# The four sums of weight blocks by adding DMAs from SBUF to SBUF, with signs moved and new orders

## The edit

VectorE's make_t is gone. GpSimd issues for each half of T1 to T4 a DMA that adds one raw block to another in SBUF; since a DMA adds, signs are moved: S1 becomes A21 - A22, S4 adds, the rank columns of the second sample are added instead of subtracted (differ_a is now add_a), and sums of chain b subtract. T1 to T4 have a semaphore for each half. ScalarE and VectorE take up the tables and some other work in a new order. Left out below are the renamed semaphore and function and the same sign in sum_piece.

```diff
@@ -257,7 +257,8 @@
             for p in {"B11": ["P5"], "B12": ["P5", "P7"], "B22": ["P5", "P7", "P6"]}[name]:
                 eng.wait_ge(table_hi[p], 2)
                 eng.wait_ge(table_lo[p], 2)
-            eng.wait_ge(t_ready["T4" if name == "B22" else "T2"], 2)
+            for h in range(2):
+                eng.wait_ge(t_ready["T4" if name == "B22" else "T2"][h], 16)
 
         def u_index(name, g):
             return u_seq.index((g, name))
@@ -301,7 +302,7 @@
 
         def wait_table_source(eng, p, h):
             if p in TABLE_SUM:
-                eng.wait_ge(t_ready[TABLE_SUM[p]], h + 1)
+                eng.wait_ge(t_ready[TABLE_SUM[p]][h], 16)
             elif TABLE_SOURCE[p] in m_biased:
                 eng.wait_ge(m_biased[TABLE_SOURCE[p]], pieces(p)[h][1])
             else:
@@ -439,10 +440,10 @@
                     nc.gpsimd.tensor_tensor(tile, tile, ident[:, :], ALU.add).then_inc(m_biased[name], 1)
 
             def make_sum(name, g):
-                one, two, op, to = {"S1": ("A21", "A22", ALU.add, s_sum[:, 0, :]),
+                one, two, op, to = {"S1": ("A21", "A22", ALU.subtract, s_sum[:, 0, :]),
                                     "S2": ("S1", "A11", ALU.subtract, s_sum[:, 1, :]),
                                     "S3": ("A11", "A21", ALU.subtract, x_block("A21")),
-                                    "S4": ("A12", "S2", ALU.subtract, s_sum[:, 1, :])}[name]
+                                    "S4": ("A12", "S2", ALU.add, s_sum[:, 1, :])}[name]
                 ins = []
                 for part in (one, two):
                     if part in BLOCKS_X:
@@ -462,6 +463,25 @@
                 if name == "S3":
                     pool.wait_ge(sum_ready["S1"], turn(g))
                 nc.gpsimd.tensor_tensor(to, ins[0], ins[1], op).then_inc(sum_ready[name], 1)
+
+            def make_t(name, h):
+
+                at, other = {"T1": ("B11", "B12"), "T3": ("B12", "B22"), "T2": ("B22", "B11"), "T4": ("B21", "B22")}[name]
+                if name == "T1":
+                    pool.wait_ge(m_biased["B12"], HK * (h + 1))
+                elif name == "T3":
+                    pool.wait_ge(m_landed["B22"][h], 16)
+                    pool.wait_ge(t_ready["T1"][h], 16)
+                elif name == "T2":
+                    pool.wait_ge(t_ready["T1"][h], 16)
+                    pool.wait_ge(t_ready["T3"][h], 16)
+                else:
+                    pool.wait_ge(m_biased["B21"], HK * (h + 1))
+                    pool.wait_ge(t_ready["T2"][h], 16)
+
+                pool.wait_ge(table_hi[TABLE_OF[at]], parts_up_to(TABLE_OF[at], h * HK + HK - 1))
+                pool.wait_ge(table_lo[TABLE_OF[at]], parts_up_to(TABLE_OF[at], h * HK + HK - 1))
+                nc.gpsimd.dma_start(m_block(at, h), m_block(other, h), accum_op=ALU.add).then_inc(t_ready[name][h], 16)
 
             nc.gpsimd.memset(ident[:, :], 0.0).then_inc(ident_ready, 1)
             pool.wait_ge(ident_ready, 1)
@@ -479,15 +499,23 @@
             gather_b(0, 0)
             gather_b(1, 0)
             gather_a(1)
+            for h in range(2):
+                make_t("T1", h)
             gather_g(1)
+            for h in range(2):
+                make_t("T3", h)
             bias_g(1)
             gather_b(0, 1)
+            for h in range(2):
+                make_t("T2", h)
             gather_b(1, 1)
             gather_g(2)
             gather_a(2)
+            for h in range(2):
+                make_t("T4", h)
             make_sum("S1", 2)
             make_sum("S2", 2)
-            differ_a(2)
+            add_a(2)
             bias_g(2)
             make_sum("S3", 2)
             make_sum("S4", 2)
@@ -653,41 +681,40 @@
                 split_left(5)
                 fill_stack(1, 0)
                 split_u("C12", 0)
-                split_table("P5")
                 split_b(1, 0)
                 copy_z("C11", 0)
                 split_left(6)
                 split_g(1)
-                split_table("P7", (0,))
                 copy_z("C21", 0)
+                split_table("P5", (0,))
                 split_u("C22", 0)
                 split_left(7)
-                split_table("P7", (1,))
+                split_table("P5", (1,))
 
             def second_pair():
                 split_first_quads(0)
                 copy_z("C12", 0)
-                split_table("P6", (0,))
                 split_first_quads(1)
                 split_u("C11", 1)
                 split_r(0, 1)
                 copy_z("C22", 0)
-                split_table("P6", (1,))
+                split_table("P7")
                 split_b(0, 1)
                 split_left(8)
                 fill_stack(0, 1)
                 split_r(1, 1)
                 split_u("C21", 1)
-                split_quads(0, 2)
                 split_b(1, 1)
                 split_left(9)
                 copy_z("C11", 1)
                 fill_stack(1, 1)
-                split_g(2)
                 split_u("C12", 1)
+                split_quads(0, 2)
                 split_left(10)
+                split_table("P6")
                 copy_z("C21", 1)
                 split_left(11)
+                split_g(2)
                 split_table("P4")
                 split_quads(1, 2)
                 split_u("C22", 1)
@@ -757,25 +784,6 @@
                                             left_hi[:, n % LEFT_RING, :, :].rearrange("p k c -> p (k c)"), ALU.subtract)\
                       .then_inc(left_lo_ready[p], 1)
 
-            def make_t(name, h):
-                one, two, at = {"T1": ("B12", "B11", "B11"), "T3": ("B22", "B12", "B12"),
-                                "T2": ("B22", "B11", "B22"), "T4": ("B21", "B22", "B21")}[name]
-
-                if name == "T1":
-                    dve.wait_ge(m_biased["B12"], HK * (h + 1))
-                elif name == "T3":
-                    dve.wait_ge(m_landed["B22"][h], 16)
-                    dve.wait_ge(t_ready["T1"], h + 1)
-                elif name == "T2":
-                    dve.wait_ge(t_ready["T1"], h + 1)
-                    dve.wait_ge(t_ready["T3"], h + 1)
-                else:
-                    dve.wait_ge(t_ready["T2"], h + 1)
-
-                dve.wait_ge(table_hi[TABLE_OF[at]], parts_up_to(TABLE_OF[at], h * HK + HK - 1))
-                dve.wait_ge(table_lo[TABLE_OF[at]], parts_up_to(TABLE_OF[at], h * HK + HK - 1))
-                nc.vector.tensor_tensor(m_block(at, h), m_block(one, h), m_block(two, h), ALU.subtract).then_inc(t_ready[name], 1)
-
             def split_table(p, h):
                 wait_table_source(dve, p, h)
                 dve.wait_ge(table_hi[p], h + 1)
@@ -801,7 +809,8 @@
 
                     dve.wait_ge(u2_ready if name == "C12" else u3_ready, turn(g))
                 ready = {"U2": u2_ready, "U3": u3_ready}.get(name) or c_summed[name]
-                nc.vector.tensor_tensor(by_piece(chain[:, to, :]), acc_data(n), by_piece(chain[:, other, :]), ALU.add)\
+                nc.vector.tensor_tensor(by_piece(chain[:, to, :]), acc_data(n), by_piece(chain[:, other, :]),
+                                        ALU.subtract if n == "b" else ALU.add)\
                   .then_inc(ready, 1)
 
             def split_u(name, g):
@@ -910,57 +919,49 @@
                 split_u("C11", 0)
                 split_r(0, 0)
                 split_table("B12", 1)
-                make_t("T1", 0)
                 split_table("P3", 0)
+                fill_stack(0, 0)
                 sum_r(0)
                 split_table("P3", 1)
-                fill_stack(0, 0)
                 split_r(1, 0)
-                make_t("T1", 1)
                 split_u("C21", 0)
                 split_b(0, 0)
                 split_left(4)
                 split_quads(0, 1)
                 fill_stack(1, 0)
-                make_t("T3", 0)
+                split_left(5)
                 split_u("C12", 0)
                 split_b(1, 0)
-                split_left(5)
+                split_left(6)
+                split_g(1)
                 split_table("P5", 0)
-                split_left(6)
-                make_t("T3", 1)
+                split_u("C22", 0)
+                split_left(7)
                 split_table("P5", 1)
-                split_u("C22", 0)
-                make_t("T2", 0)
-                split_left(7)
-                make_t("T2", 1)
 
             def second_pair():
                 split_first_quads(0)
-                split_g(1)
-                split_table("P7", 0)
-                split_table("P7", 1)
                 split_first_quads(1)
-                split_table("P6", 0)
                 split_u("C11", 1)
                 split_r(0, 1)
+                split_table("P7", 0)
                 split_b(0, 1)
-                split_table("P6", 1)
+                split_table("P7", 1)
                 fill_stack(0, 1)
                 split_left(8)
                 sum_r(1)
                 split_r(1, 1)
                 split_u("C21", 1)
-                make_t("T4", 0)
```

(27 more changed lines are left out.)

## What the kernel has to compute

```python
# x (128, 128, 1024) float32; subjects and adapter_idx (128,) int32
w = weights[subjects]                                  # (128, 128, 128)
x = x + jnp.einsum('bct,bcd->bdt', x, w)               # first layer, residual
H = jnp.einsum('btd,od->bto', x, W)                    # W (1024, 1024)
xa = jnp.einsum('btd,brd->btr', x, A[adapter_idx])     # rank 16
delta = jnp.einsum('btr,bor->bto', xa, Bm[adapter_idx]) * scalings[adapter_idx][:, None, None]
out = x + H + delta
```

## Baseline

| what | value |
|---|---|
| time, median of 3 runs | 229.48 us (227.99 to 233.31) |
| profiled execution: own time, span of its slowest core (core 2) | 230.24 us, 228.2 us |
| spans and mean granted clock of cores 0 to 7 | 227.2, 224.0, 228.2, 223.5, 225.4, 223.1, 225.7, 224.1 us; 0.996, 1.000, 0.986, 1.000, 0.998, 0.996, 1.000, 1.000 |
| busy on core 2 | TensorE 216.0 us (95%), weight load 206.6, VectorE 154.8 (68%), ScalarE 113.4 (50%), GpSimd 109.3 (48%) |
| chain that ended last, share of the span by engine | PE 87%, DMA 5%, issue 2%, DVE 2%, ACT 1%, POOL 1% |
| granted TensorE clock in 40 slices of 5.7 us | 9999979999999999999999999999999999999997 |
| DMA | 31.79 MB, 139 GB/s on average over the span |

### One profiled run, no edit

One profiled execution on the slowest core, in us unless ns is written; L12 is line 12 of the kernel. 1 busy time (PEld: TensorE's weight loads), 2 busy tenths in 40 slices (PEclk: granted clock), 3 DMA queues, 4 the chain that ended last, 5 costly groups with the idle time before them and its releaser, 6 DMA issues.

```text
span 228.2 us, 4653 instructions; the slowest of 8 cores (223.1 to 228.2 us)
## 1 busy us (share of the span) xinstructions
PE 216.0 (95%) x1621; PEld 206.6 (91%) x1621; DVE 154.8 (68%) x247; ACT 113.4 (50%) x214; POOL 109.3 (48%) x100
## 2 busy tenths in 40 slices
PE   7789889998999999999999999999999999999990
PEld 7789779998999999999999999999999999999880
DVE  3476896999999367775689449753876558842850
ACT  4454648654636545353565544562745347434251
POOL 3545874328947609471945464573647194100000
PEclk9999979999999999999999999999999999999997
DMA  6999821473011880198207850467117810440113
GB/s 140 282 307 326 231 90 34 153 289 115 23 49 52 225 277 2 17 205 297 84 3 200 174 195 35 115 163 277 46 17 205 328 52 3 172 150 2 46 46 141
DMA packets 14438, 31.79 MB, mean 139 GB/s; under 512 B 2128, under 2 KB 2128, under 8 KB 14416
## 3 DMA queue, kind: packets, MB, share of 16 engines
q1 hardware_dynamic: 10944, 20.98, 27.4%
q0 software_dynamic: 3328, 10.50, 17.9%
q10 hardware_dynamic: 144, 0.02, 0.1%
HBM read 23.09 MB, written 8.39 MB: 138 GB/s over the span
## 4 chain that ended last, share of the span: by engine, by line
PE 87%; DMA 5%; issue 2%; DVE 2%; ACT 1%; POOL 1%; ACTq 0%; DVEq 0%
PE acc_a L1054 28%; PE acc_c L1054 22%; PE acc_b L1054 20%; PE z_ps L1188 10%; DMA m_raw<-wt 3%; PE z_ps L1195 3%; DMA ids<-tokens 1%; PE acc_b L1033 1%; PE acc_a L1168 1%; PE acc_c L1168 1%; PE acc_c L1063 1%; POOL a_raw L393 1%; DVE m_lo L784 0%; DMA a_raw<-a_rows,rows 0%; PE acc_b L1063 0%
## 5 line engine op out<-in xcount | busy, mean ns | idle before, releaser
L1054 PE MATMUL acc_a<-m_lo,left_hi 128*128 128x256 f32 x176 | 36.0, 287 | 0.0
L839 DVE SCALAR_TENSOR_TENSOR b_now<-b_raw,b_now 64x1024 fp32r<-64x1024 f32 x16 | 22.0, 1372 | 11.0 <-ACT b_now L594 10.6
L1054 PE MATMUL acc_c<-m_lo,left_hi 128*128 128x256 f32 x144 | 28.8, 281 | 0.0
L1054 PE MATMUL acc_c<-m_quad,left_hi 128*128 128x256 f32 (+1 forms) x136 | 27.9, 286 | 0.0
L1054 PEld LDWEIGHTS acc_a<-m_lo,left_hi 128*128 128x128 f32 x176 | 27.8, 194 | 0.0
L1054 PE MATMUL acc_c<-m_quad,left_lo 128*128 128x256 f32 (+1 forms) x136 | 27.6, 284 | 0.0
L594 ACT ACTIVATE b_now<-b_raw 128x1024 fp32r<-128x1024 f32 x16 | 18.3, 1153 | 18.3 <-PE z_ps L1195 18.3
L1054 PE MATMUL acc_b<-m_lo,left_hi 128*128 128x256 f32 x136 | 27.2, 282 | 0.0
L393 POOL DMA_INDIRECT g_raw<-w,rows x16 | 20.4, 1273 | 11.3 <-DVE g_now L832 6.8
L393 POOL DMA_INDIRECT a_raw<-a_rows,rows x16 | 18.6, 1159 | 14.8 <-DVE m_quad L823 8.7
L756 DVE TENSOR_TENSOR left_lo<-x_in,left_hi 128x512 fp32r<-128x512 f32 x32 | 22.7, 722 | 3.1 <-ACT left_hi L515 2.0
(11 more groups left out here) (126 smaller groups left out, 522.2 us busy)
## 6 DMA issues: line engine op xcount, KB each, us to landing
x_in<-x SPq DMA_DIRECT2D x32, 256.0 KB, 6.2
out<-z_out SPq DMA_DIRECT2D x27, 256.0 KB, 2.3
m_raw<-wt SPq DMA_DIRECT2D x8, 256.0 KB, 7.0
m_raw<-wt SPq DMA_DIRECT2D x4, 512.0 KB, 11.9
out<-s_sum SPq DMA_DIRECT2D x4, 256.0 KB, 3.4
a_raw<-a_rows,rows POOLq DMA_INDIRECT x16
g_raw<-w,rows POOLq DMA_INDIRECT x16, 6.2
b_raw<-b_rows,rows POOLq DMA_INDIRECT x16, 6.6
```

What stands on the lines that cost most here:

```text
L839: nc.vector.scalar_tensor_tensor(low, b_raw[P // 2:P, s, 0:O], b_raw[P // 2:P, s, O:O + 1], low, ALU.mult, ALU.subtract)\
L1054: done = mm(cols, part[:, n % LEFT_RING, k, :], rhs, start=starts and k == 0 and part is left_hi and side is hi, stop=k == KH - 1 and part ...
```

## Measured

Slower: a run takes 3.1% more time than it did.

The changed kernel took 236.06 us (median of 4 runs, 235.88 to 236.96) against 229.0 us before (4 runs, 227.99 to 233.31): a ratio of 1.031, with a 95% interval of 1.027 to 1.035. It is slower by 7 us. Some executions of every kernel fall into a slower state, so each ratio leaves those out and compares with the kernel before run alongside, while the medians are of all runs. All eight cores lost: spans of 229.4 to 233.7 us, against 223.1 to 228.2 us.

What follows compares the result with a forecast made beforehand. TensorE was taken to bound the kernel; at best 4 us gained on the profiled core, 2 to 3 on others, less 1 to 2 us for late T2, gave about 2 us: 227.5 us, range 224.0 to 234.5.

Steps and rivals of the forecast that it cites:

- likeliest a small gain: Whole kernel: a gain of about 2 us to 227.5 us; chance of staying within 2% 0.53.
- What bounds the kernel: Whole kernel: TensorE, busy 95% of the span with 87% of the chain; VectorE's time counts only where TensorE waits.
- The gain at the stack fill: Stack fill, 2.17 us of TensorE idling: fill 1.8 to 2 us earlier, plus part of 1.7 us from the lower clock.
- the price of a half sum: Adding DMAs: a 512 KB half-sum takes 4 to 7 us in the quieter stretch from 30 us.
- the middle case: Second pair's U split: T2 lands between 45 and 54 us, need at about 47 us; 1 to 2 us given back.
- The price of a late T2: Second pair's U split waits for T2, needed at about 47 us; the middle case gives back 1 to 2 us.
- The strongest way to slower: Adding transfers take 9 us or more, T2 lands near 60 us, TensorE idles some 8 us, clock falls: about 236 us.

## Afterwards

### Why the prediction was wrong

The prediction was 227.5 us, "likeliest a small gain", with a range of 224.0 to 234.5; the kernel took 236.06 us, 1.031 of the time before.

**The main cause.** T2 (the sum of B22 and B11), made by adding DMAs, lands too late. It is the third link of a chain T1, T3, T2, and the first U block of pair 1 (a sum of products that TensorE then mixes) may be written only when T2 has read the room it lies over. On the slowest core, 7, that was at 56.3 us; ScalarE had been waiting for 8.4 us. TensorE stood idle for 5.7 to 7.4 us, depending on the core, and then ran for some 4 us at the lower clock, which cost another 1.8 us on core 7. With T2 alone put back on VectorE and all else as changed, the kernel took 228.11 us, 0.993 of the time before. That shows it: the other three adding DMAs, the moved signs and the new orders, costs and savings together, cost no time.

**What bounds the kernel** was right: TensorE, so that VectorE's saved work counts only where TensorE waits. The eight sums taken from VectorE (about 1.2 us each) bought almost nothing.

**The gain at the stack fill** was right in mechanism, smaller in size. TensorE had idled while it waited for VectorE to copy a rank mix (the stack fill), which now comes earlier in VectorE's order. The idle time there went on all cores, but before the change it was 0.9 to 1.8 us on seven of the eight cores and 2.2 us only on the profiled one, with its dip of the clock. The prediction put 2 to 3 us, at best, on the other cores; core 7 gained 1.24 us. On four of the eight cores 1.0 to 1.4 us were lost again, which the prediction did not see: GpSimd now waits for T1 to land before it adds the identity to g, the mixing matrix, and ScalarE waits for g.

**The step that failed is the price of a half sum,** "4 to 7 us" for 512 KB, taken from a load of 256 KB that lands in 6.2 us, and from it "a landing of T2 between 45 and 54 us" with "1 to 2 us of the gain" given back in the middle case. Measured: 7.7 us in the median on core 7, and 8.0, 5.6 and 12.0 us for the three links of the chain there, so that it is the last link above all that was sized too small. T2 released the U block at 52.7 to 56.3 us over the cores. Three things were left out. An adding DMA takes twice the DMA engines' time of a copy (on core 1, 21.4 against 10.6 us of all 16 engines for the 4.19 MB); with plain copies in their place, which leaves out the additions, the kernel took 230.31 us, 1.005 of before. T2 also queued behind a 0.5 MB gather that GpSimd had issued before it: with T2 put ahead of that gather the U block came about 2 us earlier (median of the cores, 54.1 to 52.0 us), its last link took 8.57 us on core 7, and the kernel took 234.67 us. And loads of x for pair 2 and stores shared the DMA engines with it: with those held back as well, the last link took 5.08 us on core 7.

**The price of a late T2** was too low as well. The prediction had the need at about 47 us, which was right (ScalarE stood ready at 47.9 us on core 7), and a landing between 45 and 54, and yet called 1 to 2 us the middle case; by its own numbers the middle lies some 2.5 us behind the need and the late end 7 us, and the dip of the clock behind the idle time was left out of it. **The strongest way to slower,** as the prediction named it, had the mechanism and the time, 236 us: late adding transfers of 9 us or more, TensorE idle for some 8 us in the second pair, the clock down again. It put T2 near 60 us; 56.3 were enough. Slower by over 2% had a chance of 0.25, and the estimate of 4 to 7 us rested on the quieter DMA stretch from 30 us in the trace before. The additions filled that stretch themselves: from 30 to 56 us on core 7 the share of busy DMA engines went from 0.46 to 0.93.

**What stays open.** The new orders alone, with all sums on VectorE, measured 1.012 (0.995 to 1.029), so their own worth is not settled. Which part of the small gain with T2 on VectorE comes from the orders and which from the three remaining DMAs was not tried. What makes the bias of g late on four cores, the wait in GpSimd's order or the place of g's rows behind T1 in the queue, was not separated. That reordering the DMAs does not help is shown for two orders only: with the gather, the loads of x and two stores moved behind T2, TensorE's wait there fell to 0 to 2.6 us but a load of x came late in its place (11.5 us to landing), and the time stayed at 236.01 us.

### What to carry to other kernels

Before work moves from an engine to a DMA, price it by a transfer of the same size and kind, double the bytes for an addition, and add what stands ahead of it in its queue and what loads share the engines at that time; a dependent chain of such transfers pays this at each link. Then look for the buffer whose reuse waits for the last link, and compare that landing with the moment TensorE needs it; move the links off that path, and leave the one on it to the fast engine (here T2: two additions of 1.2 us each on VectorE, where the second of the two transfers alone took up to 12 us). An engine that issues DMAs in a fixed order and waits between them also holds up everything else in that order.

### What the runs showed of the hardware

An adding DMA from SBUF to SBUF took twice the DMA engines' time of a plain copy: 21.4 against 10.6 us of all 16 engines for 4.19 MB on core 1, with 8.2 against 4.2 us in the median to landing, and 327 against 159 ns in the median 4 KB packet. T2's second half of 512 KB, issued behind the first, landed on core 7 in 11.98 us with a gather ahead of it and loads and stores beside it, in 8.57 us with the gather behind it, and in 5.08 us with the loads and stores held back too. The Trainium skill's page "DMA: Bandwidth & Descriptors" says, in "Issuing engines are not separate DMA queues", that transfers issued by different engines run on the same 16 DMA engines and interleave; the step from 8.57 to 5.08 us, when SyncE's loads and stores were taken from beside GpSimd's T2, agrees.
